# Table pieces moved beside batch 0's experts, joined offset and query projections, and shorter position arithmetic in a two-block Flamingo kernel

**Profiler page.** One profiled execution on the slowest core, in us unless ns is written; L12 is line 12 of the kernel. 1 busy time (PEld: TensorE's weight loads), 2 busy tenths in 40 slices (PEclk: granted clock), 3 DMA queues, 4 the chain that ended last, 5 costly groups with the idle time before them and its releaser, 6 DMA issues.

```text
span 785.3 us, 14664 instructions
## 1 busy us (share of the span) xinstructions
PE 587.0 (75%) x6028; PEld 416.3 (53%) x6038; DVE 485.2 (62%) x1173; ACT 256.6 (33%) x431; POOL 41.5 (5%) x52
## 2 busy tenths in 40 slices
PE   2354675889987889898969898989498996506724
PEld 1222223566744463687745672778177896406623
DVE  5584662656503754667978551677755377598983
ACT  0001161522372265333515345324164331201101
POOL 2700000020000000002000000000000000000001
PEclk9775596989999999999989999999589999657765
DMA  3491000044000002893400005780000785068600
GB/s 96 98 290 53 13 2 0 27 55 73 6 1 0 1 6 69 237 282 104 73 1 1 14 7 183 215 260 26 0 15 5 227 258 193 5 188 261 206 22 28
DMA packets 40234, 70.72 MB, mean 90 GB/s; under 512 B 9739, under 2 KB 26492, under 8 KB 39964
## 3 DMA queue, kind: packets, MB, share of 16 engines
q1 hardware_dynamic: 30676, 63.64, 29.4%
q10 hardware_dynamic: 9492, 6.14, 2.7%
HBM read 65.82 MB, written 3.95 MB: 89 GB/s over the span
## 4 chain that ended last, share of the span: by engine, by line
PE 49%; DVE 29%; DMA 8%; ACT 7%; issue 4%; POOL 2%; SPq 1%; POOLq 0%; ACTq 0%; DVEq 0%
PE DOWN L752 11%; PE UP L915 9%; PE RING L951 5%; DMA OHA<-scratch_positions 4%; DVE nmax L1242 3%; PE RING L956 3%; DVE xn L1027 2%; DVE OHA L1056 2%; PE RING L823 2%; PE MISC L717 2%; PE MISC L726 2%; PE SUM L738 2%; PE SUM L739 2%; DVE GV L1448 2%; DVE dots L1381 2%
## 5 line engine op out<-in xcount | busy, mean ns | idle before, releaser
L752 PEld LDWEIGHTS DOWN<-W,hT 128*128 128x128 f32 x1152 | 151.5, 194 | 24.1 <-ACT hT L663 3.4
L752 PE MATMUL DOWN<-W,hT 128*128 128x128 f32 x1152 | 153.7, 278 | 2.9 <-DVE acc L1072 2.2
L663 ACT ACTIVATE hT<-UP,b 128x512 f32<-128x512 f32 x144 | 97.9, 687 | 123.9 <-PE UP L915 123.5
L915 PE MATMUL UP<-xnTf,W 128*128 128x512 f16 x432 | 121.6, 395 | 2.3 <-ACT hT L663 1.7
L951 PE MATMUL RING<-TAB,OHA 128*128 128x32 f16 x2560 | 78.1, 179 | 39.4 <-DVE OHA L1056 21.3
L951 PEld LDWEIGHTS RING<-TAB,OHA 128*128 128x128 f16 x2560 | 74.0, 98 | 48.8 <-DVE OHA L1056 27.7
L690 ACT ACTIVATE GV<-RING 128x256 f32<-128x256 f32 x80 | 30.7, 384 | 135.6 <-PE RING L956 120.0
L1056 DVE TENSOR_SCALAR OHA<-OHA,cst 128x2048 f16<-128x2048 bf16 x80 | 59.9, 748 | 15.6 <-DMA OHA<-scratch_positions 14.0
L1242 DVE TENSOR_REDUCE nmax<-RING 128x3 f32<-128x462 f32 (+1 forms) x96 | 53.5, 584 | 22.8 <-PE RING L826 19.1
L915 PEld LDWEIGHTS UP<-xnTf,W 128*128 128x128 f16 x432 | 41.3, 101 | 32.2 <-issue 6.1
L956 PE MATMUL RING<-TAB,OHA 128*128 128x128 f16 x640 | 54.6, 235 | 0.0
(11 more groups left out here) (321 smaller groups left out, 802.3 us busy)
## 6 DMA issues: line engine op xcount, KB each, us to landing
OHA<-scratch_positions SPq DMA_DIRECT2D x80, 512.0 KB, 5.3
OHA<-scratch_tail_positions SPq DMA_DIRECT2D x48, 160.0 KB, 4.7
OHA<-scratch_positions SPq DMA_DIRECT2D x16, 160.0 KB, 4.1
hT<-in_w ACTq DMA_DIRECT2D x3, 768.0 KB, 6.4
W<-in_w ACTq DMA_DIRECT2D x3, 768.0 KB
scratch_q_parts<-qs SPq DMA_DIRECT2D x4, 384.0 KB, 2.5
QAf<-scratch_q_parts SPq DMA_DIRECT2D x3, 384.0 KB
X<-in_x ACTq DMA_DIRECT2D x4, 256.0 KB, 5.4
```

The costliest lines, as they stand in the source:

```text
L663: act.activation(hT[:, i % HS, :], UP[:, i % 2, :], ACT.Silu, bias=b1[:, e, c:c + 1], scale=1.0 / W1SCALE).then_inc(h_ready, 1)
L752: last = pe.matmul(DOWN[:, n % 2, t * 128:(t + 1) * 128], hT[:, (k + c) % HS, t * 128:(t + 1) * 128], W2[:, e, c, :], start=(c == 0), stop ...
L915: last = pe.matmul(UP[:, i % 2, :], W1[:, pw, e, c * 128:(c + 1) * 128], xnTf[:, b % 2, px], start=(n == 0), stop=(n == 2))
```

**Starting point.**

| what | before |
| --- | --- |
| median of 3 runs | 787.9 us |
| the profiled execution's own time | 787.12 us |
| its span | 785.3 us |
| TensorE matmul (PE) busy | 587.0 us, 75% |
| VectorE (DVE) busy | 485.2 us, 62% |
| ScalarE (ACT) busy | 256.6 us, 33% |
| GpSimd (POOL) busy | 41.5 us, 5% |
| the chain that ended last, by engine | PE 49%, DVE 29%, DMA 8%, ACT 7%, issue 4% |

**Task.**

```python
K = jnp.einsum('bmd,ed->bme', k, Wk) + bk          # k = v = ctx_1024, 154 rows
V = jnp.einsum('bmd,ed->bme', v, Wv) + bv
Qp = jnp.einsum('bqd,ed->bqe', q, Wq) + bq         # q = layernorm(x), x after the experts
off = jnp.einsum('bqd,ed->bqe', Qp, Woff) + boff   # 80 offsets of a row: 16 heads x 5 taps
loc_x = jnp.mod(ref + off + loc, sign_lens[:, None, None, None])
ix = ((loc_x / (key_len - 1) * 2.0 - 1.0 + 1.0) * key_len - 1.0) / 2.0
x0 = jnp.floor(ix); dx = ix - x0; i0 = x0.astype(jnp.int32); i1 = i0 + 1
sk = 0.5 * ((1 - dx) * gather(Kh, i0) + dx * gather(Kh, i1))   # sv the same with Vh
```

**Modification.** Seven T pieces leave the stretch before batch 0's A3 and stand among batch 0's experts with the eighth. Since the experts write `acc`, the weights that T reads move out of `acc` into a part of `prod`. V, P and K.1 go ahead of A1, W goes from batch 0's A3 to its experts, and the rest of the list is ordered anew. A new piece Y, in batch 0's A3, multiplies the second attention's query weights with its offset weights once on the chip, along with the biases; the offsets then come straight from the normalized rows, so that G0b has one product and one ScalarE read less. The tap numbers go into the bias in Y, and G0c takes 14 VectorE instructions in place of 18. The list is cut here to its first lines:

```diff
@@ -55,37 +55,37 @@
 ORDER = """
-    K.0 A0a.0 A0b.0 V.0 A1.0.0-2 P.0 K.1 A1.0.3 S.0 T.0.0 T.3.0 T.1.0 T.0.1 S.1 T.3.1 A2.0 T.1.1 T.2.0 S.2 A3.0.0.0-4
-    A3.0.1.0 A4a.0.0 A3.0.1.1-2 A4b.0.0 A3.0.1.3-4 A3.0.2.0 W.0 A4a.0.1 A3.0.2.1-4 A3.0.3.0-1 A4b.0.1 A3.0.3.2
-    A4a.0.2 A3.0.3.3 A4b.0.2 A3.0.3.4 A4a.0.3 A4b.0.3 A5a.0 A5b.0 F0a.0 F0b.0 F0c.0 F1.0.0.0-1 F0g.0 F0h.0 F1.0.0.2-3
-    F0d.0 F1.0.1.0-1 A0a.1 F1.0.1.2 A0b.1 T.2.1 F1.0.1.3 F1.0.2.0-3 F0e.0 A0a.2 F1.0.3.0-3 F1.0.4.0 A0b.2 F1.0.4.1-3
-    F1.0.5.0-2 A1.1.0-1 F1.0.5.3 A1.1.2 F1.0.6.0-1 A1.1.3 F1.0.6.2 A2.1 F1.0.6.3 F1.0.7.0-3 F1.0.8.0-1 A3.1.0.0-4
...
+    K.0 A0a.0 A0b.0 P.0 V.0 K.1 A1.0.0-3 S.0-1 A2.0 S.2 A3.0.0.0-1 Y.0 A3.0.0.2-4 A3.0.1.0-2 A4a.0.0 A3.0.1.3-4
+    A4b.0.0 A3.0.2.0-2 A4a.0.1 A3.0.2.3-4 A4b.0.1 A3.0.3.0-2 A4a.0.2 A3.0.3.3-4 A4b.0.2 A4a.0.3 A4b.0.3 A5a.0 A5b.0
+    F0a.0 F0b.0 F0c.0 F1.0.0.0-3 F0g.0 F0h.0 T.0.0 F1.0.1.0-3 T.3.0 F1.0.2.0-2 F0d.0 F1.0.2.3 F0e.0 A0a.1 F1.0.3.0
+    A0b.1 F1.0.3.1 T.1.0 F1.0.3.2-3 T.0.1 F1.0.4.0-3 A0a.2 T.3.1 F1.0.5.0 T.1.1 F1.0.5.1 T.2.0 A1.1.0 A0b.2
+    F1.0.5.2-3 F1.0.6.0 A1.1.1-3 W.0 F1.0.6.1-3 T.2.1 F1.0.7.0-3 A2.1 F1.0.8.0-3 F1.0.9.0-1 A3.1.0.0-1 F1.0.9.2
+    A3.1.0.2-4 A3.1.1.0-2 A4a.1.0 A3.1.1.3-4 A4b.1.0 A3.1.2.0-2 A4a.1.1 A3.1.2.3-4 A4b.1.1 A3.1.3.0-2 A4a.1.2
+    A3.1.3.3-4 A4b.1.2 A4a.1.3 A1.2.0 A4b.1.3 F1.0.9.3 A5a.1 A1.2.1 A5b.1 F0a.1 A1.2.2 F0b.1 F1.1.0.0 F0c.1 A1.2.3
+    F1.1.0.1-3 F1.1.1.0 F0g.1 F2.0 F0h.1 F1.1.1.1 A2.2 F1.1.1.2-3 F1.1.2.0 F0d.1 F1.1.2.1-2 G0a.0 A3.2.0.0 G0b.0
...
@@ -111,7 +111,7 @@
         identb = sb("identb", [128, 128], BF16)
         Wq, Wo, WqT, WoT = (sb(n, [128, 128]) for n in ("Wq", "Wo", "WqT", "WoT"))
         acc = sb("acc", [128, NT, D])
-        Wk, Wv, WkT, WvT = (acc[:, i, :] for i in range(4))
+        Wk, Wv, Wq1 = (acc[:, i, :] for i in range(3))
         WoffT = sb("WoffT", [128, HN])
         brow = sb("brow", [128, 6, 128])
         bcol = sb("bcol", [128, 3])
@@ -193,6 +193,8 @@
         prod = sb("prod", [128, NK, NT, 8, DK])
         GV = sb("GV", [128, NK, NT, H * 16])
         PT2 = prod[:].rearrange("p n t m d -> p (n t m d)")[:, 0:2 * S].rearrange("p (s q) -> p s q", s=2)
+        Wkv1 = prod[:].rearrange("p n t m d -> p (n t m d)")[:, 2 * S:2 * S + 256]
+        WkT, WvT = Wkv1[:, 0:128], Wkv1[:, 128:256]
         PTs = [PT4[:, i] for i in range(4)] + [PT2[:, i] for i in range(2)]
         dots = sb("dots", [128, NK * NT, H * 2])
         sm = sb("sm", [128, 3, NT * H])
@@ -254,8 +256,7 @@
         schedule = order()
 
         uses = {k: 1 for k in ("A0a", "A0b", "A2", "A5a", "A5b", "F0a", "F0b", "F0c", "F0d", "G0a", "G0c", "G0d",
-                               "G3a", "G3b", "G3c", "G3d", "A4b", "T")}
-        uses["G0b"] = 2
+                               "G0b", "G3a", "G3b", "G3c", "G3d", "A4b", "T", "Y")}
         misc_at, n = {}, 0
         for piece in schedule:
             misc_at[piece] = n
@@ -573,7 +574,7 @@
                     act.dma_start(W2[:, e:e + 3], w2[e:e + 3].rearrange("e (c i) d -> i e c d", i=128)).then_inc(ld_moe, 16)
                 for b in range(1, B):
                     act.dma_start(X[:, b], x[b].rearrange("(t p) d -> p t d", p=128)).then_inc(ld_x, 16)
-                for dst, src in ((WqT[:], wqT), (WoT[:], woT), (WoffT[:], woffT), (bcol[:, 2:3], bq1_col),
+                for dst, src in ((WqT[:], wqT), (WoT[:], woT), (WoffT[:], woffT), (Wq1, wq1), (bcol[:, 2:3], bq1_col),
                                  (boffr[:], boff.partition_broadcast(RR))):
                     act.dma_start(dst, src).then_inc(ld_l1, 16)
                 act.wait_ge(ld_const, 16 * 6)
@@ -663,14 +664,12 @@
                     act.activation(hT[:, i % HS, :], UP[:, i % 2, :], ACT.Silu,
                                    bias=b1[:, e, c:c + 1], scale=1.0 / W1SCALE).then_inc(h_ready, 1)
                 elif kind == "G0b":
-                    act.wait_ge(ld_l1, 16 * 5)
                     act.wait_ge(misc_ready, m + 1)
                     for t in range(NT):
                         last = act.activation(Qxs[b][:, t].rearrange("p (h w d) -> p h w d", h=H, w=2),
                                               MISC[:, t * D:(t + 1) * D].rearrange("p (h d) -> p h d", d=DK).unsqueeze(2)
                                               .broadcast_to((128, H, 2, DK)), ACT.Identity)
                     last.then_inc(misc_free, 1)
-                    evacuate(m + 1, QpTs[b], MISC[:], bias=bcol[:, 2:3])
                 elif kind == "G0d":
                     if b >= 1:
                         act.wait_ge(j_out, 16 * b)
@@ -782,7 +781,6 @@
                         pe.wait_ge(pre_pool, 3)
                         pe.wait_ge(bias_ready, 1)
                     take_misc(m)
-                    wkv = acc[:, 2:4].rearrange("p w e -> p (w e)")
                     for two in range(2):
                         o = MISC[:, two * 256:(two + 1) * 256]
                         if ch == 0:
@@ -790,8 +788,15 @@
                         else:
                             valid, rws = pickT[:, 1 + two], ctxR[:, b, two].rearrange("p s k -> p (s k)")
                         pe.matmul(o, valid, b_kv1, start=True, stop=False)
-                        last = pe.matmul(o, rws, wkv, start=False, stop=True)
+                        last = pe.matmul(o, rws, Wkv1, start=False, stop=True)
                     last.then_inc(misc_ready, 1)
+                elif kind == "Y":
+
+                    pe.wait_ge(ld_l1, 16 * 6)
+                    take_misc(m)
+                    pe.matmul(MISC[:, 0:HN], Wq1, WoffT[:], start=True, stop=True)
+                    pe.matmul(MISC[0:RR, 128:128 + HN], bcol[:, 2:3].broadcast_to((128, RR)), WoffT[:],
+                              start=True, stop=True).then_inc(misc_ready, 1)
                 elif kind == "A0a":
                     if b == 0:
                         pe.wait_ge(ld_q, 16 * 3)
@@ -870,6 +875,7 @@
                 elif kind == "A5b":
                     if b == 0:
                         pe.wait_ge(bias_ready, 1)
+                        pe.wait_ge(pre_pool, 3)
                         pe.wait_ge(ld_moe, 16 * LD_MOE)
                     rows_out(m, cxT, Wo[:], b_out)
                 elif kind == "F0a":
@@ -919,13 +925,11 @@
                         down(b, e - 1, c)
                 elif kind == "G0a":
                     if b == 0:
-                        pe.wait_ge(ld_l1, 16 * 5)
+                        pe.wait_ge(ld_l1, 16 * 6)
                     pe.wait_ge(xn_ready, norm_at["G0a", b] + 1)
                     transposes(m, xn)
                 elif kind == "G0b":
                     rows_out(m, QpTs[b], WqT[:], b_q1)
-                    take_misc(m + 1)
-                    pe.matmul(MISC[:], WqT[:], QpTs[b], start=True, stop=True).then_inc(misc_ready, 1)
                 elif kind == "G0c":
                     if b == 0:
                         pe.wait_ge(bias_ready, 2)
@@ -1162,6 +1166,15 @@
                             last = dve.tensor_tensor(entry(1)[rs, hs], rws[rs, hs], entry(0)[rs, hs], ALU.subtract)
                         last.then_inc(misc_free, 1)
                     dve.wait_ge(misc_free, m + 1)
+                elif kind == "Y":
+
+                    dve.wait_ge(ld_l1, 16 * 6)
+                    step(dve.tensor_tensor(boffr[:], boffr[:], cst[0:RR, C_REF:C_REF + HN], ALU.add))
+                    dve.wait_ge(misc_ready, m + 1)
+                    dve.tensor_copy(WoffT[:], MISC[:, 0:HN])
+                    step(dve.tensor_tensor(boffr[:], MISC[0:RR, 128:128 + HN], boffr[:], ALU.add))
+                    split_rows(b_off, boffr[:]).then_inc(bias_ready, 1)
+                    dve.nop().then_inc(misc_free, 1)
                 elif kind == "W":
 
                     dve.wait_ge(ld_const, 16 * 6)
@@ -1201,10 +1214,6 @@
                     dve.scalar_tensor_tensor(out=W1[:, 1, e:e + 3], in0=w1f[b % 2], scalar=W1SCALE,
                                              in1=W1[:, 0, e:e + 3], op0=ALU.mult,
                                              op1=ALU.subtract).then_inc(w1_ready, 1)
-                    if b == 0:
-
-                        dve.wait_ge(ld_l1, 16 * 5)
-                        split_rows(b_off, boffr[:]).then_inc(bias_ready, 1)
                 elif kind in ("A0a", "F0a", "G0a", "G3c"):
                     if kind == "A0a":
                         if b == 0:
@@ -1332,21 +1341,16 @@
 
                     p, wts = [poss[b][:, i] for i in range(5)], wtss[b]
                     dve.wait_ge(misc_ready, m + 1)
-                    dve.tensor_tensor(p[0].rearrange("p (n t h) -> p n t h", n=NK, t=NT),
+                    dve.tensor_tensor(p[1].rearrange("p (n t h) -> p n t h", n=NK, t=NT),
                                       MISC[:, 0:NT * HN].rearrange("p (t n h) -> p n t h", n=NK, t=NT),
-                                      cst[:, C_REF:C_REF + HN].rearrange("p (n h) -> p n h", n=NK).unsqueeze(2)
```

(52 more changed lines are left out.)

**Predicted.** At the start no engine is full; a chain of PE-DVE waits through the one MISC bank bounds it. 20 us earlier start, less 11 given back among the experts, plus 8 later: 17 off 787.9, so 771 us, range 761 to 781.

**Outcome.** New time over old: 0.9678, so faster.

The changed kernel takes 761.45 us, the median of four runs (758.35 to 762.45), against 787.31 us for the kernel before in the same comparison. The ratio is 0.9678 with a 95% interval of 0.9624 to 0.9732: some 25 us, or 3.2%, less. The forecast was 771 us, 761 to 781.

A forecast was written before the change was run, and what follows sets the result against it.

The forecast's parts named there:

- an earlier start: Start of the kernel: A3 of batch 0 begins at about 72 us, 20 us earlier, with T gone from the chain.
- 11 given back: Batch 0's experts: seven T pieces cost PE 9 us, and T's reads and W load DVE for 2 us.
- the dropped product: G0b of each later batch loses one product with its ScalarE read: 2.08 us in batch 3, 1 us each in the others.
- the new order: Start: two weight splits come before A2 and end near 63.5 us; the forecast's sum names no gain from reordering later batches.
- This link: Start: without T, A1 would end near 52 us, since V, P and K.1 fit into the wait for the queries.
- this limit, at 58.4 us: Start: the ScalarE halves of the two weight splits can't start before 58.4 us and end at 61.3.
- T's reads with W: Batch 0's experts: T's reads and W load DVE there, for which 2 us are added.
- The way to the slower side: Batch 0's experts: loaded DVE makes PE wait at MISC handoffs, 3 us per T piece, eight pieces, about 792 us; slower 0.04.
- the product and the positions: Batch 3's chain: one product less in G0b with its ScalarE read and four fewer DVE operations bring about 5 us.
- Four fewer position operations: Later batches' positions: four DVE operations of 0.4 to 0.5 us each are lost.

**Why the prediction was right in direction and 10 us too high.**

The kernel became 26 us faster by the medians (787.31 to 761.45 us), 17 had been forecast, and the time lies at the fast edge of the stated range, 761 to 781. No single part of the change explains it: both of its halves brought more than had been forecast. The larger half, the new list of pieces with the table pieces T moved and the arithmetic as before, gained 19 us by itself (13 to 25), where 9 had been forecast (20 for an earlier start less 11 given back); the shorter arithmetic of the second attention, in the old list, gained 13 us (9 to 18), where 8 had been forecast. Together they bring less than the sum of the two. The largest part that an experiment isolates is the second product in G0b, the piece that projects the second attention's queries: with it put back alone the changed kernel took 769.55 us, 8.1 us more by the medians and 5.5 to 6.6 by the ratios to the runs of the kernel before. By the traces the start gives a lead of 11.1 us at the end of batch 0's experts, of which 6.9 come from moving T, and the new order of the later batches is worth some 3.5 us (764.76 and 761.29 us). These sum to 20 to 23 of the 26. That the time still fell into the range is partly luck: moving T brought less than forecast, and two terms that were put too low, the dropped product and the new order, outweighed it.

- **A3 of batch 0, the second pass over the scores, would begin 20 us earlier, near 72 us.** It began at 72.17 us instead of 92.29. The preparing pieces V, P and K.1 were said to fit into the wait for the queries, with the row maxima (A1) at their end near 52 us. This link was wrong without effect: K.1 ended at 42.7 us, after the queries had landed (35.9), and the maxima at 57.85 us. But A2, the maxima's way through memory, follows two weight splits, and those wait for ScalarE, which issues DMAs until 60 us; the forecast had this limit, at 58.4 us, and it set the time. The splits ended at 65.07 us, 1.6 us later than forecast, and the rest of A2 took 7.1 us from its copy at 64.98 us, not 8.2, as its transpose had been done meanwhile (57.91 us). That these two errors cancelled was luck.
- **T among the experts would give back 9 us of PE, and T's reads with W 2 more.** With T put back before A3, batch 0's experts took 145.0 us instead of 157.6: 12.6 us, 9.7 of them PE work. The size was nearly right. The gain of T's move alone, the most visible part of the change, is thus 6.9 us at the end of batch 0's experts; at the end of the kernel the medians differ by 2.1 us only (763.55 and 761.45), with intervals of some 4 us to either side. Whether the 7 us last is open.
- **The way to the slower side, 3 us lost at every handoff of MISC, the one PSUM bank of the small products, did not occur.** Seven pieces cost 12.6 us, 1.8 us each, and most of it is PE's own work. The figure of 792 us given for it is 3 us for each of seven pieces; for the eight that it names it would be 795.
- **W, which selects the last layer, was counted as a load on VectorE alone.** This step left out ScalarE. In batch 0's A3, W's logarithms made ScalarE load its table twice, 1.28 us each, between exponentials, and PE waited 2.2 us behind the second load. Among the experts W takes three such loads, and PE waits 2.0 us there, so that W's move itself gains next to nothing by these waits. A3, without W and with its pieces reordered, took 26.8 us instead of 29.8 (72.17 to 99.01 us in the changed kernel); what of these 3 us is W's stays open. In the Trainium skill, "ScalarE: Activation LUTs", section "What ACT_TABLE_LOAD costs", a load takes about 1283 ns and a drain of about 1380 ns comes with it. The trace agrees with the first. It shows no such drain: the load at 105.90 us starts 0.02 us after the ScalarE operation before it has ended, and the next activation 1.29 us after the load's start.
- **Outside batch 3 the dropped product would count 1 us a batch.** This step failed by its size, for PE's wait was left out. The second product needed the bank that held the first, so PE waited 1.4 to 1.7 us for ScalarE's read in every batch, with nothing to do between the two: 4.5 us over batches 0 to 2 and 1.4 us in batch 3, of which 0.6 us are left. With the product's own time, about 1 us at full clock and 2.08 us in batch 3, this makes some 10 us by the traces; putting it back cost 5.5 to 8.1 us. All of the arithmetic by itself, in the old order, brought 13 us, where 8 had been forecast.
- **In batch 3 the product and the positions would bring about 5 us.** From the norm's scaling to the last weight the preparation took 19.71 us before and 15.06 us now, 4.7 us less. With the product put back it took 18.44 us (650.80 to 669.24), so 3.4 us are the product with its read and 1.3 us the positions. This step was right.
- **Four fewer position operations.** There are three: the count is 15 instructions now, not 14, against 18. The run with the old positions and the run with the new, both with the product, took 769.63 and 769.55 us, too close to tell apart.
- **The rest of the new list was given no time.** With the old order from the end of batch 0's experts on, the changed kernel took 764.76 us, and unchanged in the same comparison 761.29 us, so the later part of the new list is worth some 3.5 us, with ratios whose intervals overlap (0.9743 and 0.9692). The waits shown do not single out one cause of these 3.5 us.

**What to carry to other kernels.**

Price a dropped operation with the wait that it forces inside its own piece: two products through one bank cost the read between them as well, and here that wait (1.4 to 1.7 us) was larger than the product at full clock (about 1 us). Moving work out of a chain into a full stage returns only the difference, here 7 of 19.5 us, and the way to know it is to read the stage that receives the work. Activations of other functions cost table loads wherever they stand, here two among exponentials and three among the experts, so count the loads at the new place too before moving them.

**What the runs showed of the hardware.**

Around PE's wait of 7.7 us for the second attention's weighted sums the granted clock falls to half, the lower of its two levels, 1.2 of 2.4 GHz, and how long it stays there differs between executions of one kernel: in one it was back at full at 545 us, in the other at about 560 us. Six runs of the changed kernel took 757.1 to 767.78 us, and the two stages around this wait differed by 6.0 us between two profiled executions of it.
